# Two graph layers: new x rows completed before any projection, 32 tiles gathered raw and converted in place

### What is the reference?

```python
edge_index = stack([src, dst])
h = maximum(_layernorm(x), 0.0)
x = x + _L0_gnn_ref(h, src, dst, W, b_lin, alpha, bias)
h = maximum(_layernorm(x), 0.0)
x = x + _L1_gnn_ref(h, edge_index, edge_attr_64, edge_weight, ...)

def _L0_gnn_ref(nodes, senders, receivers, W, b_lin, alpha, bias):
    x = nodes @ W + b_lin
    snd, rcv = concatenate([senders, loop]), concatenate([receivers, loop])   # loop = arange(n): the own term
    feat = concatenate([x[snd], x[rcv]], 1).reshape(-1, H, 2 * C)             # heads 0, 1 see the sender, 2, 3 the receiver
    logits = leaky_relu(sum(feat * alpha, -1), 0.2)
    e = exp(logits - segment_max(logits, rcv)[rcv])
    att = e / segment_sum(e, rcv)[rcv]
    return segment_sum(att[:, :, None] * x[snd].reshape(-1, H, C), rcv).reshape(-1, H * C) + bias

def _L1_gnn_ref(x, edge_index, edge_attr, timestamps, ...):
    ef = (relu(edge_attr @ We1 + be1) @ We2 + be2) * sigmoid(timestamps[:, None] @ Wt + bt)
    row, col = edge_index
    msg = relu(concatenate([x[row], ef], 1) @ Wn1 + bn1) @ Wn2 + bn2
    return segment_sum(msg, col) + x
```

### What was edited?

The middle and the last stage are now in one block. All units first run through the statistics, the own terms and the sums, so that all new x rows exist before the first is normalized; they are stored in a third table. GpSimd gathers the first 8 groups (32 tiles) of the last stage from that table, raw, and they are converted (normalized, projected, biased) in their slots as units 13 to 20 behind the 13 units of nodes. The ring of the last stage has 12 groups instead of 8 and lies in the space of the weight sums. In the first stage the own terms of heads 2 and 3, which need no weight, are turned and copied into `acc` before the sums begin, so that GpSimd's own term in the middle stage covers heads 0 and 1 only. ScalarE clears `acc` instead of GpSimd; the single-row tiles start at group 22 instead of 15.

```diff
+RAW1 = 8
+RG1 = 12
+WORK1 = UNITS + RAW1
...
+                    def turn_own(w):
...
+                        for j in range(size(w)):
+                            last = pe.transpose(row_sums[w % 2][:, j * P:(j + 1) * P], feat[:, starts(w) + j, 0:CH], ident[:, :])
+                        last.then_inc(own_t, 1)
+                    for w in range(UNITS_A):
+                        turn_own(w)
...
+                    def keep_own(w):
+                        act.wait_ge(own_t, w + 1)
+                        m = size(w) * P
+                        act.copy(acc[SH * HC:, starts(w) * P:starts(w) * P + m], row_sums[w % 2][SH * HC:, 0:m]).then_inc(own_in, 1)
...
+            rows = acc_w[:, 0:RG1 * GE].rearrange("p (k t c) -> p k t c", k=RG1, t=TG)
...
+                    load(0)
+                    load(1)
+                    for u in range(UNITS):
+                        sp.wait_ge(mixed, u + 1)
+                        sp.dma_start(rows_of(table3, u), x_rows[:, blocks(u), :]).then_inc(x1_out, 16)
+                    for u in range(UNITS):
+                        sp.wait_ge(rows1, u + 1)
+                        sp.dma_start(rows_of(table2, u), given1(u)).then_inc(table1_out[u % PROJ_SLOTS], 16)
...
+                    def own_term(u):
+                        mine = feat[:, blocks(u), 0:SH * HC]
+                        gp.wait_ge(cb_ready, 1 if u < EARLY else 2)
+                        gp.tensor_tensor(heads(mine), heads(mine), per_head(own_scale, u, SH), ALU.mult).then_inc(owned, 1)
+                        gp.wait_ge(owned, u + 1)
+                        gp.tensor_tensor(x_rows[:, blocks(u), 0:SH * HC], x_rows[:, blocks(u), 0:SH * HC], mine, ALU.add).then_inc(own, 1)
...
+                    for u in range(UNITS):
+                        own_term(u)
+                    gp.wait_ge(x1_out, 16 * UNITS)
+                    for g in range(RAW1):
+                        gather(g, table3)
+                    for q in range(PROJ_SLOTS):
+                        gp.wait_ge(table1_out[q], 16 * len(range(q, UNITS, PROJ_SLOTS)))
+                    for g in range(RAW1, GROUPS):
+                        if g >= RG1:
+                            gp.wait_ge(radd, g - RG1 + 1)
+                        gather(g, table2)
...
+                    for u in range(UNITS):
+                        turn_stats(u)
+                    for u in range(UNITS):
+                        turn_sums(u)
+                    pe.wait_ge(b_in, 16 * 2)
+                    for u in range(WORK1 + 1):
+                        if u < WORK1:
+                            turn(u)
+                        if u >= 1:
+                            project(u - 1)
...
+                    for u in range(UNITS):
+                        mix(u)
+                        if u + 2 < UNITS:
+                            scaled_sums(u + 2)
+                    dve.wait_ge(b_in, 16 * 2)
+                    for s in range(WORK1 + 4):
+                        if s < WORK1:
+                            statistics(s)
+                        if 1 <= s <= WORK1:
+                            scale(s - 1)
+                        if s >= 4:
+                            evacuate(s - 4)
...
                     def third_product(g):
                         pe.wait_ge(efd, g + 1)
+                        if g == 0:
+                            pe.wait_ge(rows1, WORK1)
```

More of the change, by code:

```diff
@@ L51 @@
 LINE_STEP = 15
-LINE_TILES1 = [g * TG for g in range(LINE_STEP, GROUPS, LINE_STEP)]
+LINE_TILES1 = [g * TG for g in range(LINE_STEP + 7, GROUPS, LINE_STEP)]
+RAW1 = 8
+RG1 = 12
+WORK1 = UNITS + RAW1
+PROJ_SLOTS = 3
 LINE_SLOTS = 3
@@ L115, in gnn_layers @@
             bias_all = sb("bias_all", [P, CH], st=st)
+            dst_int = sb("dst_int", [P, TILES], i32, st)
+            first_all = sb("first_all", [P, TILES], i32, st)
             dn = sb("dn", [SH * (RT + 2) - 2, 2, P + 2], i32, st)
@@ L165, in gnn_layers @@
                                  "logits_in", "table_out"))
-            zero_done, w2_in, raw_idx_in = sem("zero_done"), sem("w2_in"), sem("raw_idx_in")
+            zero_done, w2_in, raw_idx_in, own_t, own_in = (sem(n) for n in ("zero_done", "w2_in", "raw_idx_in", "own_t", "own_in"))
             def starts(w):
@@ L513, in _ @@
                     at = first_of(0)
-                    dve.wait_ge(zero_done, ZERO_PARTS)
+                    dve.wait_ge(zero_done, 2 * ZERO_PARTS + 1)
+                    dve.wait_ge(own_in, UNITS_A)
                     rescale(0, at)
@@ L575, in _ @@
                             project(s - 1)
+                    def turn_own(w):
+                        if w == 0:
+                            pe.wait_ge(logits_in, UNITS_A)
+                            pe.wait_ge(copied, WORK)
+                        if w >= 2:
+                            pe.wait_ge(own_in, w - 1)
+                        for j in range(size(w)):
[3 more added lines that the diff above has]
+                        turn_own(w)
                     pe.wait_ge(set_done, 5 + 2 * SH + 3 * len(sizes))
@@ L709, in _ @@
                         keep(s - 1)
+                    def keep_own(w):
+                        act.wait_ge(own_t, w + 1)
+                        m = size(w) * P
+                        act.copy(acc[SH * HC:, starts(w) * P:starts(w) * P + m], row_sums[w % 2][SH * HC:, 0:m]).then_inc(own_in, 1)
+                    for w in range(UNITS_A):
+                        keep_own(w)
                     act.wait_ge(set_done, 5 + 2 * SH + 3 * len(sizes))
@@ L781, in gnn_layers @@
             part = sb("part", [P, 2, UB, CH], st=st)
+            normed1 = sb("normed1", [P, 2, UB, CH], st=st)
             turned1 = sb("turned1", [P, 2, UB * P], st=st)
[L783 to L811, removed]
@@ L1020, in gnn_layers @@
-        with ExitStack() as st:
-            rows = sb("rows", [P, RG, TG, CH], st=st)
+            proj = sb("proj", [P, PROJ_SLOTS, UB, CH], st=st)
+            moments = sb("moments", [P, WORK1 * UB, 6], st=st)
+            mean_var = sb("mean_var", [P, WORK1 * UB, 2], st=st)
+            std1 = sb("std1", [P, WORK1 * UB + 1], st=st)
+            rstd1 = sb("rstd1", [P, WORK1 * UB], st=st)
+            shift1 = sb("shift1", [P, WORK1 * UB], st=st)
+            rows = acc_w[:, 0:RG1 * GE].rearrange("p (k t c) -> p k t c", k=RG1, t=TG)
@@ L1037, in gnn_layers @@
             msg = sb("msg", [P, 2, TG, P], st=st)
+            (b_in, sw_t, b_chain, e_in, e_done, s_t, cb_ready, ca_ready, owned, own, cleared, sums_kept, parted, mixed, moments_done, mean1, std_done1,
+             rstd_done, norm1, hrelu1, turned1_s, relu1_s, proj1, rows1, x1_out) = (
+                sem(n) for n in ("b_in", "sw_t", "b_chain", "e_in", "e_done", "s_t", "cb_ready", "ca_ready", "owned", "own", "cleared", "sums_kept", "parted",
+                                 "mixed", "moments_done", "mean1", "std_done1", "rstd_done", "norm1", "hrelu1", "turned1_s", "relu1_s", "proj1", "rows1",
+                                 "x1_out"))
+            table1_out = [sem(f"table1_out{q}") for q in range(PROJ_SLOTS)]
+            count_kept = sem("count_kept")
+            own_scale, sum_scale = parts[:, 1], parts[:, 0]
+            gathered = [sem(f"gathered{k}") for k in range(RG1)]
             w1_in, base1, oh1, h1, r1, h2, gt, efd, z1, radd, r2, agg1, acc1 = (
@@ L1043, in gnn_layers, with heads, per_head, upto @@
             line_index1_in, line_added = sem("line_index1_in"), sem("line_added")
+            def heads(v):
+                return v.rearrange("p b (h c) -> p b h c", c=HC)
+            def per_head(v, u, n):
+                return v[:, blocks(u), 0:n].unsqueeze(3).broadcast_to([P, upto(u + 1) - upto(u), n, HC])
+            def upto(u):
+                return min(u * UB, NB)
+            def blocks(u):
+                return slice(upto(u), upto(u + 1))
+            def each(u):
+                return range(upto(u), upto(u + 1))
+            def members(u):
+                return len(each(u)) if u < UNITS else UB
+            def before(u):
+                return sum(members(v) for v in range(u))
+            def held(u):
+                return slice(u * UB, u * UB + members(u))
+            def taken1(u):
+                return x_rows[:, blocks(u), :] if u < UNITS else rows[:, u - UNITS]
+            def normed_of(u):
+                return feat[:, blocks(u), 0:CH] if u < UNITS else normed1[:, u % 2]
+            def given1(u):
+                return proj[:, u % PROJ_SLOTS, 0:members(u), :] if u < UNITS else rows[:, u - UNITS]
+            def psum_rows(b, u):
+                return b[:, 0:members(u) * P].rearrange("p (m c) -> p m c", c=CH)
             def line_of(g):
@@ L1049, in fetched @@
             def fetched(g):
-                return sum(16 * (TG if line_of(v) is None else TG - 1) for v in range(g % RG, g + 1, RG))
+                return sum(16 * (TG if line_of(v) is None else TG - 1) for v in range(g % RG1, g + 1, RG1))
             def edges(g):
```

(185 more changed lines are left out.)

197 lines of the change are left out of this document (9 added, 188 removed).

### What did one profiled run look like?

How to read it: one execution, slowest core, us unless ns; L and a number is a source line. 1 busy time by engine, 2 the same in 40 slices (tenths; PEclk the granted TensorE clock), 3 DMA queues, 4 the chain that set the end, 5 groups by cost and what they waited for, 6 DMA issues and landing times. The chain is left out here.

```text
span 2200.0 us, 41630 instructions
## 1 busy us (share of the span) xinstructions
PE 1551.1 (71%) x8640; PEld 1068.2 (49%) x8640; DVE 1438.2 (65%) x5138; ACT 887.1 (40%) x2728; POOL 1596.3 (73%) x1675
## 2 busy tenths in 40 slices
PE   5356556565545544555559889899898989898986
PEld 4344444443334433334445556555555655555555
DVE  8667676665565655656666666666666767666765
ACT  8434435342433424335254434333343434333431
POOL 7777777777777777776167777777777777777773
PEclk9666566666565666756689999989899989989898
DMA  7222222222222222222035555554455454455443
GB/s 197 54 56 57 57 55 57 56 57 56 57 56 56 56 56 57 55 54 45 3 95 144 143 138 139 141 140 135 118 140 140 114 150 135 135 140 140 118 132 86
DMA packets 101756, 210.13 MB, mean 96 GB/s; under 512 B 33596, under 2 KB 64924, under 8 KB 91519
## 3 DMA queue, kind: packets, MB, share of 16 engines
q0 software_dynamic: 52416, 108.24, 20.9%
q1 hardware_dynamic: 46451, 98.25, 16.0%
q10 hardware_dynamic: 2636, 0.98, 0.2%
HBM read 197.67 MB, written 9.67 MB: 94 GB/s over the span
## 5 line engine op out<-in xcount | busy, mean ns | idle before, releaser
L1106 POOL DMA_INDIRECT rows<-table,index x819 | 777.5, 949 | 256.1 <-issue 243.4
L336 POOL DMA_INDIRECT rows<-table,index x771 | 735.6, 954 | 235.2 <-issue 227.9
L479 DVE TENSOR_SCALAR onehot<-iota_row,dst_rel 128x128 f32<-128x128 f32 x832 | 248.9, 300 | 207.2 <-PE pair L632 177.2
L632 PE MATMUL pair<-onehot,rows 128*128 128x128 f32 x1638 | 342.2, 373 | 32.7 <-ACT rows L754 32.7
L1173 ACT ACTIVATE msg<-pre 128x512 f32<-128x512 f32 x208 | 131.0, 630 | 579.5 <-DVE pre L1203 546.8
L754 ACT ACTIVATE rows<-rows,edge_w 128x32 f32<-128x32 f32 x1638 | 352.5, 310 | 1.6 <-DVE line L416 0.6
L484 DVE TENSOR_TENSOR acc<-acc,pair 128x256 f32 x832 | 349.1, 420 | 3.2 <-issue 1.5
L632 PEld LDWEIGHTS pair<-onehot,rows 128*128 128x128 f32 x1638 | 293.7, 269 | 103.6 <-ACT rows L754 70.5
L1148 PE MATMUL bank<-onehot,msg 128*128 128x128 f32 x1664 | 246.9, 296 | 111.7 <-ACT msg L1173 111.4
L1221 DVE TENSOR_TENSOR acc<-acc,bank 128x128 f32 x832 | 238.6, 287 | 131.9 <-issue 26.7
L1139 PEld LDWEIGHTS bank<-wn1b,ef 128*128 128x128 f32 x1664 | 238.8, 207 | 117.5 <-issue 106.8
(11 more groups left out here) (151 smaller groups left out, 1125.9 us busy)
## 6 DMA issues: line engine op xcount, KB each, us to landing
ts<-in_ts SPq DMA_DIRECT2D x52, 1024.0 KB
rows_x<-table SPq DMA_DIRECT2D x1664, 0.5 KB
ea<-in_ea_t SPq DMA_DIRECT2D x52, 512.0 KB
rows_y<-table SPq DMA_DIRECT2D x1664, 0.5 KB
rows<-table,index POOLq DMA_INDIRECT x1590
table<-feat SPq DMA_DIRECT2D x16, 195.0 KB
table<-proj SPq DMA_DIRECT2D x12, 256.0 KB, 2.3
out<-x_rows SPq DMA_DIRECT2D x6, 448.0 KB, 3.2
```

The lines of the kernel that those rows point to most:

```text
L336: gp.indirect_dma_start(rows0[:, n % (RING * TG), :], None, table1, bass.IndirectOffsetOnAxis(index[:, n:n + 1], 0)).then_inc(half_in[g % ...
L479: dve.tensor_scalar(onehot[:, n // TG % 2, n % TG, :], iota_row[:, :], dst_rel[:, n:n + 1], None, ALU.is_equal).then_inc(oh0, 1)
L632: last = pe.matmul(row_sums[g % 2][:, t * P:(t + 1) * P], row_of(g * TG + t)[:, 0:CH], onehot[:, g % 2, t, :], start=True, stop=True)
L1106: gp.indirect_dma_start(rows[:, g % RG, t, :], None, table2, bass.IndirectOffsetOnAxis(index[:, n:n + 1], 0)).then_inc(gathered[g % RG], 16)
```

### How fast was the old version?

| | us or share |
|---|---|
| median of 3 runs | 2196.17 |
| the profiled execution's own time, and its span | 2201.85, 2200.0 |
| GpSimd (POOL) busy | 1596.3 (73%) |
| TensorE matmul (PE) busy | 1551.1 (71%) |
| VectorE (DVE) busy | 1438.2 (65%) |
| ScalarE (ACT) busy | 887.1 (40%) |
| last gather issue of the first stage | 1033.0 |
| first and last gather issue of the last stage | 1144.9, 2171.1 |

### Did it help?

The edit saved 1.7% of the run time.

The changed kernel takes 2158.57 us (median of 4 runs, 2157.82 to 2160.36) where the kernel before takes 2196.35 us on the same chip: 37.8 us less, a ratio of 0.9831 with a 95% interval of 0.982 to 0.9843.

The account below looks back on a forecast made before the run. The prediction took GpSimd's serial issue of 819 gathers to bound the last stage: 2196 us, less 34 for the earlier first gather, plus 2 for a short wait, gives 2164 us, between 2155 and 2179 us.

Parts of the forecast that it names:

- The last stage is bound by the issue of the gathers, so an earlier start is worth its full length: Last stage: GpSimd issues 819 gathers in series, 0.95 us each plus about 0.3 us; starting 34 us earlier saves 34 us.
- The softmax shares of units 3 to 12 are ready 6.9 us earlier: Middle stage: with statistics run straight through, these shares should be ready near 1090 us, not 1096.9.
- An own term (each node's own part of the attention sum) of half width takes 1.75 us: Middle stage, GpSimd: an estimated 1.75 us a unit where 2.35 us passed before; ten units end near 1107 us.
- A store of 3 us, first gather 34 us earlier: Before the last stage: after a store of about 3 us, the first gather starts at 1110 us instead of 1144.9.
- Conversion at 2.3 us a unit, table ready before the raw gathers end: Before the gathers from the projected table: 13 units give it near 1147 us; the 32 raw gathers end at 1150 us.
- The first sender sum (the add that frees a slot of the ring) comes just before its slot is needed again; 2 us off for a short wait: Last stage: first sum near 1168 us, slot needed at 1170 us; 2 us added to the time for a short wait.
- The loop catches up at 3.9 us a group: Last stage: in bursts the loop runs 3.9 us a group against 5.0 us of gathering.
- The feared other side: Last stage: a loop no faster than 4.9 us a group sets the end, 2201 us; chance of any slower time 0.05.
- The longer start of the first stage disappears in its ring: First stage: 17 added transposes and copies, about 10 us, cost nothing in the end.

### Why was the prediction right?

**The main cause.** The last stage is 819 gathers issued by GpSimd in series, 0.947 us each and 0.30 us between, and the time moves with the start of the first of them. The change moves that start forward by 37.2 us (74.8 instead of 112.0 us after the first stage's last gather), and the kernel is 37.8 us faster. Shown from the other side: with no group gathered raw (from the new x rows, before they are projected), GpSimd sat idle before its first gather for 37.06 us, where it is 5.09 with eight, and the time was 2192.5 us instead of 2158.6; with four raw groups it sat idle for 13.19 us in the middle of the gathers and the time rose by 14.9 us. The Trainium skill (Perfetto Trace Analysis, What "DMA-bound" means) lists the issuing engine's sequencer, its track solid with DMA instructions, as a bound of its own beside the 16 DMA engines. The trace agrees on the bound: the DMA engines are 49% busy in the last stage, while GpSimd has no gap above 0.3 us; but the track is not solid, as those 0.30 us stand between any two gathers.

Step by step:

- *The last stage is bound by the issue of the gathers, so an earlier start is worth its full length.* Right. From first to last gather it took 1023.9 us after and 1026.2 us before, and the tail behind it 28.9 us in both.
- *The softmax shares of units 3 to 12 are ready 6.9 us earlier.* Mis-sized: 10.9 us. The prediction had the statistics run straight through and named no change in TensorE's pace. In the trace TensorE turned all 49 blocks in 7.5 us instead of 16.8: it no longer stood still for 4.5 us, it turned eight blocks of the sums (1.7 us) later, and its granted clock rose from 0.50 (1.2 GHz) to 1.00 (2.4 GHz) before 1073 us, while it was turning, so that a unit took 0.44 us instead of 0.85. Before the change the clock rose as the engine fell idle and was back at 0.50 when it went on. Part of this is luck: in the variants of the changed kernel, in which this step is the same, the 49 blocks took 7.2 to 8.3 us, as the clock rose sooner or later.
- *An own term (each node's own part of the attention sum) of half width takes 1.75 us.* Right: 1.71. With full width put back the kernel took 2169.5 us, 10.9 us more, so this half of the change matters, but only since the x rows now lead straight to a gather. Without raw gathers, the halved own terms, the straight softmax, the deeper ring and the single block together were worth 4.0 us.
- *A store of 3 us, first gather 34 us earlier.* Mis-sized by 3.2 us: 37.2. (The prediction's own times, 1144.9 and 1110, give 34.9.) From the last own term to the first gather it took 5.1 us, 2.1 us more than supposed; the shares gave back 4.0. The two misses cancel in part.
- *Conversion at 2.3 us a unit, table ready before the raw gathers end.* Right: 2.2 us, and GpSimd went from the raw gathers to the others with a gap of 0.3 us.
- *The first sender sum (the add that frees a slot of the ring) comes just before its slot is needed again; 2 us off for a short wait.* The order was right and the margin about as supposed: the sum ended at 1160.4 us, and the gather into its slot went out at 1163.1 us, 2.7 us later, where the prediction had 1168 and 1170. The wait did not occur: the longest in the last stage was 0.3 us behind a sender sum, as between any two gathers. These 2 us and the 3.2 of the start make up the 5.4 us by which the forecast was too long. That the slots were needed shows with a ring of 8 groups: GpSimd waited 18.55 us and the kernel took 2176.8 us.
- *The loop catches up at 3.9 us a group.* Right: 3.86 us over the first 21 groups. The feared other side, a loop no faster than its average of 4.9 us, would have ended at 2201 us. It fell: the 4.9 us are the gathers' pace, since without raw gathers the same loop ran at 5.04 us a group, waiting for them.
- *The longer start of the first stage disappears in its ring.* Right in the outcome, but the ring had little to do. The copies of the own terms put off the first logits by 10.1 us (89.2 against 79.0 us), the first sums only by 1.2 us (107.45 against 106.21): most of the copying ran beside VectorE's preparation of the masks and maxima, for which TensorE had waited 4.6 and 6.3 us before and now waits 3.0 in all. The gathers were not put off: without the copies the stage's last gather started at 1029.6 us, with them at 1028.4.

### What carries over to other kernels?

When one engine issues a stage's transfers in series, look at what it does just before the stage and ask which of its transfers need less than the whole input; here moving those forward was worth nearly their full issue time, up to the moment when the input was ready. Count the slots as well: transfers that start early are consumed late, and the ring has to hold all that lies between (8 groups instead of 12 cost 18.2 us here). Work taken off an engine pays only where that engine's result is waited for, so price a bundle of changes in the order in which they unlock each other (the parts beside the raw gathers gave 4.0 us without them, the whole 37.8).

### What did the runs show of the hardware?

GpSimd and VectorE slow each other when both work on tensors in SBUF. Timeline of the changed kernel, VectorE's add to the x rows beside GpSimd's in two places, and after GpSimd has ended:

```profile
1082.11 0.68 DVE L1185 TENSOR_TENSOR x_rows<-x_rows,part 128x512 f32<-128x512 f32 x1
1082.15 1.23 POOL L963 TENSOR_TENSOR x_rows<-x_rows,feat 128x256 f32<-128x256 f32 x1
...
1086.95 0.97 DVE L1185 TENSOR_TENSOR x_rows<-x_rows,part 128x512 f32<-128x512 f32 x1
1087.45 1.06 POOL L963 TENSOR_TENSOR x_rows<-x_rows,feat 128x256 f32<-128x256 f32 x1
...
1098.65 0.68 DVE L1185 TENSOR_TENSOR x_rows<-x_rows,part 128x512 f32<-128x512 f32 x1
```

VectorE's add takes 0.68 us alone, and 0.97 us where it lies beside GpSimd's multiply and add. GpSimd's add takes 1.06 us there, and took 0.72 us at 1074.83 while VectorE was reducing statistics from PSUM. The loss need not fall on both: at 1082 us VectorE's add kept its 0.68 us and GpSimd's took 1.23. VectorE's multiply that reads one input from PSUM took 0.69 us beside GpSimd and after it had ended. With the own terms at full width, GpSimd's add took 1.59 us in this stretch, where it took 1.26 us before the change at 1080.26 with VectorE idle; each operation was longer, and the shares came 1.8 us later as well, one of VectorE's small subtractions taking 1.15 us where it took 0.30. The Trainium skill (GPSIMD Engine Reference, Key points) says that GpSimd shares its SBUF interfaces with VectorE and contends with VectorE instructions that have two SBUF inputs; the trace agrees, and gives the sizes.
